# Load slots of half a block, and six hi buffers for the whole run, in a fused graph-normalisation kernel

**Profile.** The page is one execution under the profiler, slowest core; times in us unless marked ns, Lnnn a source line. Parts: engine busy times, 40 slices in busy tenths (PEclk is TensorE's granted clock), DMA queues, the critical chain, the costliest instruction groups (busy, mean ns, idle before and its releaser), DMA issues.

```text
span 973.9 us, 8512 instructions
## 1 busy us (share of the span) xinstructions
PE 834.2 (86%) x2720; PEld 500.0 (51%) x2720; DVE 625.8 (64%) x903; ACT 491.2 (50%) x589; POOL 130.6 (13%) x124
## 2 busy tenths in 40 slices
PE   0087797797898989989898999899999988999996
PEld 0032332342343444545565666566766655777774
DVE  0321511522424445777888797978888889899996
ACT  6444043052140523537473646368696645598882
POOL 3000000000000100000000000000011129254333
PEclk9999999999999999999999999999999999999998
DMA  8999999999999999999999999999999998788692
GB/s 360 421 419 421 421 417 421 419 420 421 419 420 420 419 420 420 419 420 420 419 414 365 378 401 357 390 345 422 419 384 419 412 411 346 292 348 334 265 383 110
DMA packets 57211, 378.05 MB, mean 388 GB/s; under 512 B 6480, under 2 KB 6480, under 8 KB 12624
## 3 DMA queue, kind: packets, MB, share of 16 engines
q1 hardware_dynamic: 57168, 377.51, 95.3%
HBM read 373.29 MB, written 4.19 MB: 388 GB/s over the span
## 4 chain that ended last, share of the span: by engine, by line
PE 40%; DMA 32%; DVE 16%; issue 6%; ACT 4%; SPq 1%; POOL 1%; ACTq 0%; DVEq 0%; POOLq 0%
DMA slot<-adj_dram 24%; PE prod L494 11%; DVE slot_r L587 8%; DMA slot<-flat_dram 7%; PE resident L494 7%; PE prod L507 5%; PE prod L511 5%; PE prod L509 5%; ACT slot L791 2%; PE resident L507 2%; DVE part L580 2%; PE resident L511 2%; PE resident L509 2%; ACT hi L784 1%; DVE part L581 1%
## 5 line engine op out<-in xcount | busy, mean ns | idle before, releaser
L494 PE MATMUL prod<-slot,y 128*128 128x512 f32 x704 | 323.8, 602 | 36.0 <-DMA slot<-adj_dram 29.2
L791 ACT ACTIVATE slot<-slot 128x2048 f32<-128x2048 f32 (+3 forms) x124 | 181.4, 1463 | 239.9 <-DMA slot<-flat_dram 239.9
L587 DVE TENSOR_TENSOR slot_r<-slot,hi 128x1024 fp32r<-128x1024 f32 x204 | 251.6, 1258 | 72.0 <-ACT hi L784 71.4
L784 ACT ACTIVATE hi<-slot 128x1024 fp32r<-128x1024 f32 x204 | 210.0, 1053 | 167.6 <-DMA slot<-adj_dram 112.5
L494 PEld LDWEIGHTS prod<-slot,y 128*128 128x128 f32 x704 | 132.6, 192 | 190.7 <-issue 182.0
L595 DVE TENSOR_TENSOR acc<-acc,prod 128x512 f32<-128x512 f32 x163 | 110.4, 681 | 120.7 <-PE prod L494 117.1
L509 PE MATMUL prod<-slot_r,y_hi 128*128 128x512 f32 x416 | 163.9, 394 | 0.0
L507 PE MATMUL prod<-hi,y_hi 128*128 128x512 f32 x306 | 143.0, 467 | 11.5 <-DVE slot_r L587 11.3
L494 PE MATMUL resident<-slot,y 128*128 128x512 f32 x256 | 117.5, 597 | 15.0 <-DMA slot<-adj_dram 15.0
L511 PE MATMUL prod<-hi,y_lo 128*128 128x512 f32 x306 | 119.7, 391 | 0.0
L509 PEld LDWEIGHTS prod<-slot_r,y_hi 128*128 128x128 f32 x416 | 78.3, 188 | 26.9 <-issue 13.4
(11 more groups left out here) (72 smaller groups left out, 648.1 us busy)
## 6 DMA issues: line engine op xcount, KB each, us to landing
slot<-adj_dram SPq DMA_DIRECT2D x256, 1024.0 KB, 14.1
slot<-flat_dram SPq DMA_DIRECT2D x92, 1024.0 KB, 15.7
xin<-x_dram SPq DMA_DIRECT2D x16, 256.0 KB, 10.4
slot<-x_dram SPq DMA_DIRECT2D x16, 256.0 KB, 9.2
out_dram<-slot SPq DMA_DIRECT2D x16, 256.0 KB, 5.3
lam_sb<-lam_dram SPq DMA_DIRECT2D x1, 0.5 KB, 2.8
```

The source lines that it names most:

```text
L494: mm = pe.matmul(bank(x), y[:, p, k * D:(k + 1) * D], slots[b.slot][:, k * W:(k + 1) * W], start=(begins and done == 1), stop=(last and do ...
L587: nc.vector.tensor_tensor(slots_r[b.slot][:, cols], slots[b.slot][:, cols], hi_part(n, F32), ALU.subtract).then_inc(lo_ready, 1)
L784: nc.scalar.activation(hi_part(n), slots[b.slot][:, h * HALF:(h + 1) * HALF], ACT.Copy).then_inc(hi_ready, 1)
L791: ins = nc.scalar.activation(part_of, part_of, ACT.Copy, accum_out=flat_sum[:, b.r, k, j:j + 1])
```

**Starting point.**

| What | Value |
|---|---|
| Median of 3 runs | 977.34 us (975.83 to 978.46) |
| The profiled execution: its own time, its span | 975.75 us, 973.9 us |
| PE (matmul) busy | 834.2 us (86%) |
| DVE busy | 625.8 us (64%) |
| ACT busy | 491.2 us (50%) |
| DMA, all | 378.05 MB, mean 388 GB/s |
| Loads of adj, pieces of 1024 KB | 256 for the products and held blocks, 92 flat |

**Computes.**

```python
lambda_max = 1.0 + relu(lambda_)
alpha = (2.0 * lambda_max - 2.0) / lambda_max
beta = 2.0 / lambda_max
Ak = alpha * I + beta * adj
d = Ak.sum(axis=1) ** -0.5            # 0 where infinite
A = d[:, None] * Ak * d[None, :]
out = layernorm(x + A @ x)            # over the last axis, eps 1e-5
```

**Patch.** Each block is loaded as two halves (512 KB, 4 KB per partition), each with a slot, a round and a release of its own; 17 slots of 8 KB become 32 of 4 KB. The host lays adj and the flat pieces out by halves, so that each half is contiguous per partition. Each half is waited for by itself: the product waits for the second half only before its third matmul. A slot's next load waits for the half that was in it. HI_BUFS goes from 4 to 6; from step 11 on the two wide slots add one buffer each, which makes 8 as before. The flat sums are two ScalarE instructions a block, one for each half, and flat_sum keeps two panels instead of sixteen and is not cleared; ScalarE no longer waits for pool_set at its start. In the choice of a slot, one whose last use was a product counts as free two places later (AFTER_PRODUCT).

```diff
-SLOTS = 17
+SLOTS = 32
-HI_BUFS = 4
+HI_BUFS = 6
-EPI_SLOTS = 5
+EPI_SLOTS = 10
+AFTER_PRODUCT = 2
...
-        return n % HI_BUFS if n < self.wide_half else (n - self.wide_half) % (HI_BUFS + 2 * WIDE_SLOTS)
+        return n % HI_BUFS if n < self.wide_half else (n - self.wide_half) % (HI_BUFS + WIDE_SLOTS)
...
         def freed(s):
-            return self.release[last[s]] if last[s] else 0
+            if last[s] is None:
+                return 0
+            b, h = last[s]
+            return self.release[b] + h / 2 + (0 if b.flat else AFTER_PRODUCT)
...
+            for h in range(2):
+                s = min(free, key=freed)
+                assert last[s] is None or self.release[last[s][0]] < self.at[b]
+                rounds[s] += 1
+                b.slot[h], b.round[h], b.before[h] = s, rounds[s], last[s]
+                last[s] = (b, h)
...
-        slots_r = [sb(f"slot_r{s}", [P, K * W], F32R) for s in range(SLOTS)]
+        slots_r = [sb(f"slot_r{s}", [P, HALF], F32R) for s in range(SLOTS)]
...
             def load(b):
-                if b.after_sum is not None:
-                    sp.wait_ge(summed, b.after_sum)
-                if b.after_flat is not None:
-                    sp.wait_ge(flat_summed, b.after_flat)
-                if b.after_product is not None:
-                    sp.wait_ge(multiplied, b.after_product)
-                sp.dma_start(slots[b.slot][:, :], adj_block(b)).then_inc(slot_loaded[b.slot], 16)
+                for h in range(2):
+                    if b.before[h]:
+                        slot_free(sp, b.before[h])
+                    sp.dma_start(slots[b.slot[h]][:, :], adj_half(b, h)).then_inc(slot_loaded[b.slot[h]], 16)
...
-                wait_load(pe, b)
...
                 for k in plain:
                     done += 1
+                    if k % 2 == 0:
+                        wait_load(pe, b, k // 2)
...
             def flat_sums(b):
-                wait_load(act, b)
-                for k, j, lo, hi_ in flat_parts(b.piece, flat_of[b.r]):
-                    part_of = slots[b.slot][:, lo:hi_]
-                    ins = nc.scalar.activation(part_of, part_of, ACT.Copy, accum_out=flat_sum[:, b.r, k, j:j + 1])
-                ins.then_inc(flat_summed, 1)
+                if b.piece == 0 and b.r >= 2:
+                    act.wait_ge(folded, b.r - 1)
+                for h in range(2):
+                    wait_load(act, b, h)
+                    for k, j, lo, end in flat_parts(2 * b.piece + h, flat_of[b.r]):
+                        part_of = slots[b.slot[h]][:, lo:end]
+                        ins = nc.scalar.activation(part_of, part_of, ACT.Copy,
+                                                   accum_out=flat_sum[:, b.r % 2, k, j:j + 1])
+                    ins.then_inc(flat_summed, 1)
...
-            act.wait_ge(pool_set, 1)
```

More of the change, by code:

```diff
@@ L58, in __init__, with done @@
         self.halves = []
-        self.slot = self.round = None
-        self.after_sum = self.after_flat = self.after_product = None
+        self.slot, self.round, self.before = [None, None], [None, None], [None, None]
+    def done(self, h):
+        return 2 * (self.flat_no if self.flat else self.m) + h + 1
 class Item:
@@ L257, in freed, with take, flat_parts @@
         def freed(s):
-            return self.release[last[s]] if last[s] else 0
+            if last[s] is None:
+                return 0
+            b, h = last[s]
+            return self.release[b] + h / 2 + (0 if b.flat else AFTER_PRODUCT)
+        def take(count):
+            slots = sorted(free, key=freed)[:count]
+            free.difference_update(slots)
+            return slots, [last[s] for s in slots]
         for b in self.loads:
             if self.epi is None and b in late and b.sum_no is None:
-                self.epi = sorted(free, key=freed)[:EPI_SLOTS]
-                self.epi_before = [last[s] for s in self.epi]
-                free -= set(self.epi)
+                self.epi, self.epi_before = take(EPI_SLOTS)
             if self.wide is None and b in wide:
[L266 to L292, removed]
+                self.wide, self.wide_before = take(WIDE_SLOTS)
+            for h in range(2):
[4 more added lines that the diff above has]
+                last[s] = (b, h)
+def flat_parts(i, n):
+    full = n // 2
+    if i < K * full:
+        return [(i // full, i % full, 0, HALF)]
+    i -= K * full
+    return [(2 * i, full, 0, W), (2 * i + 1, full, W, HALF)]
 def gnn_resnorm(nc, x, adj, flat, lam, out):
@@ L301, in gnn_resnorm @@
     flat_from = {r: sum(flat_of[q] for q in range(r)) for r in flat_of}
-    PARTS = max((p[1] + 1 for r, n in flat_of.items() for j in range(n) for p in flat_parts(j, n)), default=1)
+    PARTS = max((n + 1) // 2 for n in flat_of.values())
     held_sums = {st.t + 1: len(st.sums) for st in plan.steps}
@@ L309, in gnn_resnorm @@
     first_resident = NP - RESIDENT
-    adj_rows = adj.rearrange("c r p f -> (c r p) f")
+    adj_rows = adj.rearrange("c r h p f -> (c r h p) f")
     x_rows = x.rearrange("(r p k) d -> (r p) (k d)", p=P, k=K)
@@ L339, in gnn_resnorm @@
         rs = sb("rs", [P, 5, K])
-        flat_sum = sb("flat_sum", [P, NP, K, PARTS])
+        flat_sum = sb("flat_sum", [P, 2, K, PARTS])
         flat_all = sb("flat_all", [P, K])
@@ L353, in gnn_resnorm @@
         with ExitStack() as early:
-            slots = [early.enter_context(nc.sbuf_tensor(f"slot{s}", [P, K * W], F32)) for s in range(SLOTS)]
-        slots_r = [sb(f"slot_r{s}", [P, K * W], F32R) for s in range(SLOTS)]
+            slots = [early.enter_context(nc.sbuf_tensor(f"slot{s}", [P, HALF], F32)) for s in range(SLOTS)]
+        slots_r = [sb(f"slot_r{s}", [P, HALF], F32R) for s in range(SLOTS)]
         prod = ps("prod", [P, BANKS * 512])
@@ L390, in gnn_resnorm, with adj_half, rows_k @@
         stored = sem("stored")
-        def adj_block(b):
+        def adj_half(b, h):
             if b.flat:
-                return flat[flat_from[b.r] + b.piece]
-            return adj_rows[(b.c * NP + b.r) * P:(b.c * NP + b.r + 1) * P, :]
+                return flat[2 * (flat_from[b.r] + b.piece) + h]
+            at = 2 * (b.c * NP + b.r) + h
+            return adj_rows[at * P:(at + 1) * P, :]
+        def rows_k(b, k):
+            return slots[b.slot[k // 2]][:, k % 2 * W:(k % 2 + 1) * W]
         def bank(x):
@@ L403, in hi_part @@
             j = plan.hi_buf(n)
[L404 to L407, removed]
+            part_of = hi[:, j, :] if j < HI_BUFS else slots_r[plan.wide[j - HI_BUFS]][:, :]
+            return part_of if dtype == F32R else part_of.bitcast(F32)
         def panel(r):
@@ L412, in panel, with wait_load, slot_free @@
             j = r - first_resident
-            return slots[plan.epi[K]][:, j * W:(j + 1) * W]
+            return slots[plan.epi[NP // 2 + j // 2]][:, j % 2 * W:(j % 2 + 1) * W]
         def turned(e):
             return row_ps[:, :] if e % 2 else prod[:, (BANKS - 1) * 512:BANKS * 512]
[L418 to L428, removed]
+        def wait_load(eng, b, h):
+            eng.wait_ge(slot_loaded[b.slot[h]], 16 * b.round[h])
+        def slot_free(eng, before):
+            b, h = before
+            eng.wait_ge(flat_summed if b.flat else multiplied, b.done(h))
         def own_x(e):
-            return slots[plan.epi[e // K]][:, e % K * W:(e % K + 1) * W]
+            return slots[plan.epi[e // 2]][:, e % 2 * W:(e % 2 + 1) * W]
         def by_k(ap):
@@ L445, in load @@
             def load(b):
-                if b.after_sum is not None:
-                    sp.wait_ge(summed, b.after_sum)
-                if b.after_flat is not None:
-                    sp.wait_ge(flat_summed, b.after_flat)
-                if b.after_product is not None:
-                    sp.wait_ge(multiplied, b.after_product)
-                sp.dma_start(slots[b.slot][:, :], adj_block(b)).then_inc(slot_loaded[b.slot], 16)
+                for h in range(2):
+                    if b.before[h]:
+                        slot_free(sp, b.before[h])
+                    sp.dma_start(slots[b.slot[h]][:, :], adj_half(b, h)).then_inc(slot_loaded[b.slot[h]], 16)
             def load_own(e, x):
-                slot_free(sp, plan.epi_before[e // K])
+                slot_free(sp, plan.epi_before[e // 2])
                 sp.dma_start(own_x(e), x_rows[x.r * P:(x.r + 1) * P, :]).then_inc(xe_loaded[e], 16)
@@ L493, in product @@
                     done += 1
-                    mm = pe.matmul(bank(x), y[:, p, k * D:(k + 1) * D], slots[b.slot][:, k * W:(k + 1) * W],
+                    if k % 2 == 0:
+                        wait_load(pe, b, k // 2)
+                    mm = pe.matmul(bank(x), y[:, p, k * D:(k + 1) * D], rows_k(b, k),
                                    start=(begins and done == 1), stop=(last and done == K),
@@ L508, in product @@
                                   skip_group_check=x.resident is not None)
```

(54 more changed lines are left out.)

**After the run.** Run time went up by 1.2%.

After the change the kernel takes 988.61 us (median of 4 runs, 987.88 to 990.32) against 977.36 us before: a ratio of 1.0119, 95% interval 1.0099 to 1.0139, so about 11 us slower. The profiled execution took 987.88 us with a span of 986.1 us. Ratios are given as recorded, over runs in the faster state, and so are not exactly the quotients of the medians: two of the four runs of the first experiment and one of the ten of the third were in a slower state with a lower granted clock.

A forecast was written before the change was run, and what follows sets the result against it. Loads were taken to bound the kernel up to about 500 us, PE and DVE to be full from 900 us on. 977.3 + 14 for smaller rows - 6 for earlier releases and buffers gave about 985 us, range 970 to 997.

The forecast's parts named there:

- the loads set the pace up to about 500 us: Early stretch: DMA at full share and 419 GB/s sets the pace, with PE busy 91.41 of 100 us.
- The +14 us for the smaller rows: Loading at full rate, 480 us: 4 KB rows make loads 2 to 7% dearer, taken as 3%, so +14 us.
- nothing later hides the loss: After the load-paced stretch: PE has little slack, so the +14 us of slower loading cannot be hidden.
- The -6 us for earlier releases and more hi buffers: PE idle time between 500 and 700 us, 12.7 us: earlier halves and two more hi buffers win back about half.
- The strongest way to the other side: Loads: 4 KB rows load as fast as 8 KB, +14 falls away, about 970 us; any faster result was given 0.22.

The follow-up runs named there:

- the first experiment: The kernel before with each 1024 KB load issued as two DMAs of 64 partitions in 8 KB rows; 1566.91 us, ratio 1.5735.
- the third: The kernel before with 16 whole slots instead of 17, six hi buffers instead of four, one wide slot instead of two; 976.47 us, ratio 1.0005.

**Why the prediction was right, and which of its terms was not.**

The forecast was 985 us; measured were 988.6 us. The main cause of the loss is the one it named: the change halves the row of each load from 8 KB to 4 KB, and the load rate falls from 420 to 409 GB/s. With 4 KB rows put into the old kernel alone, one DMA per block and all slots and buffers as they were, it took 989.01 us, against 975.63 us with 8 KB rows beside it: 13.4 us more. That is the whole loss.

- **That the loads set the pace up to about 500 us** held. The late point moved with the rate: the eighth panel's scale came 11.2 us later, out of 12.2 us at the end. If 480 us of loading stretched by 420/409, that would be 12.9 us.
- **The +14 us for the smaller rows** was right in kind and nearly in size: 13.4 us were measured. That the size came out so well was partly luck. Two rounded rates around a load in 2 KB rows were read as 20% dearer; a run with all blocks in 2 KB rows showed 387 GB/s, 420/387 = 1.085, so 8.5%. A third of 20%, for a fixed cost per row, is 7%, which would have made +34 us and about 1005 us in all. Only taking the low side of an estimate of 2 to 7% brought it to 3%, and 420/409 is 2.7%, a third of the measured 8.5%. A difference of 3 in rates that are rounded to 1 does not carry an estimate of a few per cent.
- **That nothing later hides the loss** held. From the eighth panel to the sixteenth the kernel took 313.3 us before and 314.5 us after; from there to the end 179.6 and 179.3 us.
- **The -6 us for earlier releases and more hi buffers** is the term that failed; by the medians everything in the change but the rows was worth 2 us. The smaller rows alone cost 13.4 us and the whole change 11.3 us, and the two ratios (1.0144, interval 1.0129 to 1.0159, and 1.0119, interval 1.0099 to 1.0139) overlap, so even these 2 us are not clear of nothing. Six hi buffers with 16 whole slots, in 8 KB rows, took 976.47 us against 975.63 us. Halves with four hi buffers took 988.86 us, beside 989.01 us for whole slots with 4 KB rows. The slots did come free earlier, with 427.3 us of SyncE's waits for them in sum against 593.6 us in that pair, but the DMA engines at full share moved 409 GB/s either way. ACT's wait for hi buffers fell by 16.7 us in sum, but its wait for loads before the same copies rose by 19.9 us, and the stage between the eighth and the sixteenth panel did not get shorter. The forecast took PE's idle time there (12.7 us between 500 and 700 us) as time that halves and buffers could win back; the two runs show no gain in the whole time from either. All of PE's waits in that stage end with a lo part of DVE, 16.2 us before and 16.9 us after, with DVE busy 83 to 87 of 100 us; the hi buffers stand before ACT's copies, and shortening their wait did not bring the lo parts sooner. What holds the lo parts back there was not isolated.
- **The strongest way to the other side**, that 4 KB rows load as fast as 8 KB rows, did not occur.

**What to carry to other kernels.**

Where loads set the pace, the contiguous row per partition is part of the price of a finer slot: here 8 to 4 KB cost 2.6% of the rate, whether a block came in one DMA or in two, and 4 to 2 KB, in one DMA, another 5.4%. Before slots are split, ask which wait the earlier release ends; in this kernel the loads were issued earlier into DMA engines that were already at full share, and 13.4 us were paid for what by the medians was 2 us. Price the two sides apart: the row length can be changed alone by the layout in memory, and the buffers alone with whole slots.

**What the runs showed of the hardware.**

- The rates fit a fixed cost per row. For each of 16 engines, row length over rate gives 16 x 8192 / 420 = 312.1 ns, 16 x 4096 / 409 = 160.2 ns and 16 x 2048 / 387 = 84.7 ns. The first two give 8.3 ns fixed and so 84.2 ns for 2 KB, which is what was then measured within 1%. The rates are rounded to 1 GB/s, which leaves the 8.3 ns, an estimate, uncertain by some 0.8 ns.
- The number of DMAs cost nothing visible: one of 1024 KB or two of 512 KB per block, both in 4 KB rows, ran at 409 GB/s. The Trainium skill, page "DMA: Bandwidth & Descriptors", section "Rules for kernel authors", asks for at least 1 MiB per DMA for the highest bandwidth; in this stream halving the DMA below that did not lower the rate. Several loads are in flight in it: between 100 and 480 us, in 4 KB rows, one of 1024 KB took 18.5 us from issue to landing, while 409 GB/s move one in 2.6 us. The same page, section "iDMA fabric — 4 AXI ports for 8 engines, asymmetric across TPBs", gives 408.7 GB/s for a stream of 1 MiB loads in 4 KiB rows, and the trace agrees with 409.
- A load into 64 of the 128 partitions ran at half the rate, 222 GB/s with the DMA engines at full share, though loads for both halves were queued one behind the other. The Trainium skill, page "SBUF — State Buffer", section "Door 1: The DMA port swizzle", says that partitions 0 to 63 reach only 8 of the 16 ports. Its section "Can I just issue two DMAs to hit both halves?" says that two transfers are not joined so as to use all 16. The halved rate agrees with both.
